# Raw weights of the next layer loaded in pieces between stores, and sixteen expert blocks a round with one load of their numbers

## The chip, the cores and the metric

The kernel runs on one core of a Trainium2 chip. Its engines work side by side, each through its own queue in order: TensorE (PE; its weight loads are PEld), VectorE (DVE), ScalarE (ACT), GpSimd (POOL) and SyncE (SP), which only starts transfers. They wait for each other by semaphores, and 16 DMA engines move the data. The metric is the device time of one execution in microseconds, taken as the median of several runs.

## The reference

Two transformer layers over 32 x 64 tokens of width 256. The first has cross attention and then a mixture of 32 experts, of which each token takes the six best; the second has linear attention and a feed-forward block with 4-bit weights. The change lies in the experts of the first layer and in the loading of the second layer's weights:

```python
    def _L0_ffn_ref(hidden_states, gate_w, wg, wu, wd, sg, su, sd):
        ...
        scores = jax.nn.sigmoid(x @ gate_w)
        topk_w, topk_i = jax.lax.top_k(scores, TOP_K)
        topk_w = topk_w / (jnp.sum(topk_w, axis=-1, keepdims=True) + 1e-20)
        combine = jnp.sum(jax.nn.one_hot(topk_i, N_EXP, dtype=topk_w.dtype) * topk_w[..., None], axis=1)
        g = jnp.einsum('td,edf->tef', x, wg)
        u = jnp.einsum('td,edf->tef', x, wu)
        act = jax.nn.silu(g) * u
        routed = jnp.einsum('tef,efd,te->td', act, wd, combine)
        ...
    x = x + jnp.tanh(g_xattn[0]) * _L0_xattn_ref(_layernorm(x, axis=-1), ctx_2048, ctx_2048)
    x = x + jnp.tanh(g_ffn[0]) * _L0_ffn_ref(_layernorm(x, axis=-1), L0_ffn_gate_w, ...)
    x = x + jnp.tanh(g_xattn[1]) * _L1_xattn_ref(_layernorm(x, axis=-1), ctx_2048, L1_xattn_Wq, ...)
    x = x + jnp.tanh(g_ffn[1]) * _L1_ffn_ref(_layernorm(x, axis=-1), L1_ffn_w_up_q, ...)
```

## The kernel before

The stages follow each other with a barrier of all engines between them: attention of layer 0 (`head_attention`), the router and the shared expert (`route`), the routed experts (`experts`), the preparing of layer 1's weights beside the adding up of the experts' results (`transposed_norm`), and then layer 1.

`route` sorts the token-expert pairs by expert into blocks of 128 slots. Each expert's last block may be partly empty; 127 blocks (`BLOCKS`) are the most that can occur, and all of them are worked off. Slots that are not filled name token 0. `plan.token` holds the token of each slot, `plan.expert` the number of each block's expert, with four zeros ahead of it.

`experts` runs one block after the other through the engines. POOL gathers the 128 tokens of block b (L1087) into one of four buffers `xg`, as soon as TensorE has turned the block four earlier. TensorE transposes them (`turn_x`, L1124), VectorE copies them out (`lift_x`, L1175), TensorE multiplies by the expert's gate and up weights (`up`, L1133), ScalarE takes the SiLU (L1159), VectorE multiplies (L1181), TensorE transposes again (`turn_hidden`, L1141), VectorE copies out (L1187), TensorE multiplies by the down weights (`down`, L1148), ScalarE copies the result (`y`, L1165), and SP stores it (L1097) from one of four buffers.

The order on each engine is written out by `pipelined`: in every step each stage works on the block that its lag gives, so TensorE does `up` of block b, `turn_x` of b + 2, `down` of b - 4 and `turn_hidden` of b - 1. It writes the first steps and the last ones as straight code and the steps between as a loop of one round each. On TensorE a round holds eight blocks. Which weights `up` and `down` take is a number in a register; at the first block of a round one instruction loads the numbers of twelve blocks (eight, and the four before them, which `down` still has to do) from `plan.expert` (L1110). VectorE also computes the six columns of the combining weights (`weigh`, L1194 to L1200) in its first six steps.

`raw_weights` holds the buffers of layer 1's weights, 3.4 MB, and a function that starts their 13 transfers (L1252, L1255). SP calls it first thing in `experts`, ahead of the stores. They are used in the stage after `experts`.

Of the kernel before, what the change touches and what calls it, by code (L numbers as in the profile page):

```python
# [8 lines left out]
I32 = mybir.dt.int32  # L9
# [4 lines left out]
P = 128  # L14
# [3 lines left out]
KT = D // P  # L18
# [3 lines left out]
BLOCKS = TOK * TOP // P + EXPERTS - 1  # L22
# [19 lines left out]
def pipelined(eng, n, unroll, stages):  # L42


    most = max(lag for lag, _ in stages)
    head = -(-(most + 2) // unroll) * unroll
    trips = max(0, (n - head) // unroll)
    if trips < 2:
        head, trips = n + most, 0
    for k in range(head):  # L50
        for lag, f in stages:
            if 0 <= k - lag < n:
                f(k - lag, (k - lag) % unroll)
    if trips:
        with eng.Fori(0, trips) as it:
            for r in range(unroll):
                for lag, f in stages:
                    f(it * unroll + (head + r - lag), (head + r - lag) % unroll)
        for k in range(head + trips * unroll, n + most):
            for lag, f in stages:  # L60
                if 0 <= k - lag < n:
                    f(k - lag, (k - lag) % unroll)
# [614 lines left out]
def plan_tensors(nc, ctx):  # L677

    sb, _ = scope(nc, ctx, "right")
    plan = Core()
    plan.comb = sb("comb", [P, NT, EXPERTS])
    plan.key = sb("key", [P, NT, EXPERTS])
    plan.top = sb("top", [P, NT, 8])
    plan.slot = sb("slot", [P, NT, 8], I32)
    plan.token = sb("token_of", [P, P], I32)
    plan.expert = sb("expert_of", [1, P + 4], I32)
    plan.weight = sb("weight_of", [P, TOP, NT])
    return plan  # L690


def route(nc, c, i, w, plan, xn_dram, lent):
# [4 lines left out]
    with ExitStack() as ctx:  # L698
        sb, sem = scope(nc, ctx)
# [33 lines left out]
        pad_ready, one_more, sig_ready, best_ready, cut_ready = (  # L733
            sem("pad_ready"), sem("one_more"), sem("sig_ready"), sem("best_ready"), sem("cut_ready"))
# [15 lines left out]
        expert_row = c.ps[0:1, 6, 0:P]  # L750
# [202 lines left out]
        def _(dve):  # L953
            nc.vector.memset(sig[:, :, EXPERTS:], -1.0).then_inc(pad_ready, 1)
            nc.vector.memset(ends[:, :, 0:LEFT], 0.0).then_inc(pad_ready, 1)
            nc.vector.memset(plan.expert[:, 0:4], 0)
            def choose(ch):
                if ch == 0:
                    dve.wait_ge(pad_ready, 2)
# [89 lines left out]
                    add(1 if t == 6 else 2)  # L1049
            nc.vector.tensor_scalar(plan.slot[:, :, :].rearrange("p t k -> p (t k)"), flat, 1.0, 0.0, ALU.subtract, ALU.max)  # L1050
            dve.wait_ge(expert_turned, 1)
            nc.vector.tensor_copy(plan.expert[:, 4:], expert_row)
            dve.wait_ge(tabled, NT)
            nc.vector.tensor_copy(plan.token[:, :], table)
            add(3)


def experts(nc, c, w, plan, xn_dram, y_dram, layer1_load):


    with ExitStack() as ctx:
        sb, sem = scope(nc, ctx)
        RING = 4
# [6 lines left out]
        part = sb("part", [P, 2, NT, EXPERTS])  # L1070
# [19 lines left out]

        @block.sync
        def _(sp):
            layer1_load(sp)

            def store(b, r):
                sp.wait_ge(y_ready, b + 1)
                sp.dma_start(y_dram[bass.ds(b * P, P), :], y[:, r, :]).then_inc(stored[r], 16)  # L1097

            pipelined(sp, BLOCKS, RING, [(0, store)])
            for r in range(RING):  # L1100
                sp.wait_ge(stored[r], 16 * len(range(r, BLOCKS, RING)))

        @block.tensor
        def _(pe):
            pe.wait_ge(w.loaded, 16 * w.LOADS)
            ROUND, experts_of = 8, []

            def up_expert(b, r):
                if r == 0:
                    _, experts_of[:] = nc.values_load_multi_w_load_instructions(  # L1110
                        plan.expert[0:1, bass.ds(b, ROUND + 4)], engines=[mybir.EngineType.PE], min_val=0, max_val=EXPERTS - 1,
                        skip_runtime_bounds_check_because="route takes the minimum with the last expert")
                return experts_of[r + 4]

            def down_expert(b, r):
                behind = isinstance(b, int) and b >= BLOCKS // ROUND * ROUND + 4
                return experts_of[(r + 4) % ROUND + (ROUND if behind else 0)]

            def turn_x(b, r):
                pe.wait_ge(gathered[r % RING], 4 * (b - r % RING) + 16)  # L1120
                if past(b, 2):
                    pe.wait_ge(x_lifted, b - 1)
                for k in range(KT):
                    mm = nc.tensor.transpose(x_turn(r)[:, k, :], xg[:, r % RING, k * P:(k + 1) * P], c.ident[:, :])  # L1124
                mm.then_inc(x_turned, 1)

            def up(b, r):
                e = up_expert(b, r)
                pe.wait_ge(x_lifted, b + 1)
                if past(b, 2):  # L1130
                    pe.wait_ge(gated, b - 1)
                for k in range(KT):
                    mm = nc.tensor.matmul(gate_up(r), xt[:, r % RING, k, :], w.gate_up[:, bass.ds(e, 1), k, :].rearrange("p a f -> p (a f)"),  # L1133
                                          start=(k == 0), stop=(k == KT - 1))
                mm.then_inc(gu_ready, 1)

            def turn_hidden(b, r):
                pe.wait_ge(gated, b + 1)
                if past(b, 2):
                    pe.wait_ge(h_lifted, b - 1)  # L1140
                nc.tensor.transpose(h_turn(r), hidden[:, r % 2, :], c.ident[:, :]).then_inc(h_turned, 1)  # L1141

            def down(b, r):
                e = down_expert(b, r)
                pe.wait_ge(h_lifted, b + 1)
                if past(b, 2):
                    pe.wait_ge(y_ready, b - 1)
                nc.tensor.matmul(result(r), ht[:, r % RING, :], w.down[:, bass.ds(e, 1), :].rearrange("p a d -> p (a d)"),  # L1148
                                 start=True, stop=True).then_inc(down_done, 1)

            pipelined(pe, BLOCKS, ROUND, [(ROUND, up), (ROUND - 2, turn_x), (ROUND + 4, down), (ROUND + 1, turn_hidden)])
# [82 lines left out]
def raw_weights(nc, ctx, i):  # L1234

    sb, sem = scope(nc, ctx, "right")
    HT = HID // P
    w = Core()
    w.square = {n: sb("raw_" + n, [P, KT, D]) for n in ("Wq", "Wg", "Wo")}
    w.kv = sb("raw_Wkv", [P, 2 * KT, D])  # L1240
    w.up_q, w.up_scale = sb("up_q", [P, HT, D], I32), sb("up_scale", [P, HT, D // QBLOCK])
    w.down_q, w.down_scale = sb("down_q", [P, KT, HID], I32), sb("down_scale", [P, KT, HID // QBLOCK])
    w.up_a, w.down_a = sb("up_a", [P, KT, RANK]), sb("down_a", [P, HT, RANK])
    w.bg, w.b_up, w.b_down = sb("bg", [P, KT]), sb("b_up", [P, HT]), sb("b_down", [P, KT])
    w.loaded, w.LOADS = sem("layer1_loaded"), 13

    def load(sp):
        rows = lambda n: i["L1_" + n].rearrange("(a p) d -> p a d", p=P)
        for t, n in ((w.square["Wq"], "xattn_Wq"), (w.square["Wg"], "xattn_Wg"), (w.square["Wo"], "xattn_Wo"), (w.kv, "xattn_Wkv"),
                     (w.up_q, "ffn_w_up_q"), (w.up_scale, "ffn_w_up_scale"), (w.down_q, "ffn_w_down_q"),  # L1250
                     (w.down_scale, "ffn_w_down_scale"), (w.up_a, "ffn_w_up_lora_a"), (w.down_a, "ffn_w_down_lora_a")):
            sp.dma_start(t[:, :, :], rows(n)).then_inc(w.loaded, 16)  # L1252
        with nc.allow_non_contiguous_dma(reason="one bias per partition"):
            for t, n in ((w.bg, "xattn_bg"), (w.b_up, "ffn_b_up"), (w.b_down, "ffn_b_down")):
                sp.dma_start(t[:, :], i["L1_" + n].rearrange("(a p) -> p a", p=P)).then_inc(w.loaded, 16)  # L1255

    w.load, w.lowest = load, nc.sbuf_top
    return w
# [499 lines left out]
def flamingo(nc, i, out):  # L1758
    c = Core()
    with ExitStack() as ctx:  # L1760
        sb, _ = scope(nc, ctx)
# [15 lines left out]
        with ExitStack() as held:  # L1777
            plan = plan_tensors(nc, held)
            layer1 = raw_weights(nc, held, i)
            with ExitStack() as early:  # L1780
                w = expert_weights(nc, early)
                route(nc, c, i, w, plan, xn_dram, layer1.lowest)
                experts(nc, c, w, plan, xn_dram, y_dram, layer1.load)
            c.WH, c.WL = sb("WH", [P, 13, 512], F32R), sb("WL", [P, 13, 512], F32R)
            c.half_bg, c.b_up, c.gated_b_down = sb("half_bg", [P, KT]), sb("b_up1", [P, HID // P]), sb("gated_b_down", [P, KT])
            with ExitStack() as early:
                transposed_norm(nc, c, "xattn1_", prepare_weights(nc, early, c, i, layer1), combine_parts(nc, early, c, plan, y_dram))
# [29 lines left out]
```

## Time and profile before

| | us |
|---|---|
| median of three runs (894.37 to 896.35) | 894.9 |
| the profiled execution | 895.17 |
| its span, first to last instruction | 893.3 |
| TensorE busy in it | 669.3 |
| VectorE busy | 542.0 |
| ScalarE busy | 385.8 |
| POOL busy | 352.3 |

The span is what the profile shows; the execution's own time holds some 1.9 us around it. Busy shares are means over stages with different limits, so the rows further down come from the stage that the change touches. In the timeline a row gives the start, the busy time, the engine, the line of the code and the operation; the bracket gives how long the engine stood still before it and what ended that. A `q` behind an engine's name marks its sequencer, which waits, branches, loads registers or issues transfers while the engine itself is idle.

### The profile page before, as it was taken

The page shows a single profiled execution, that of the slowest core. Times are in us where ns is not written, and L with a number is a line of the kernel's source. Part 1 is how long each engine was busy: PE and PEld are TensorE (multiplying, and loading weights), DVE is VectorE, ACT ScalarE, POOL GpSimd, SP SyncE. Part 2 cuts the span into 40 slices and gives each one's busy share as a digit, 9 for nine tenths or more (in the row PEclk, how much of TensorE's full clock was granted, in tenths as well). Part 3 has the DMA queues.
Part 4 walks back from the last instruction along what each step waited for, and adds up shares of the span by engine and source line. Part 5 has one row for each costly group of instructions (what it writes and reads, how often), then busy time and mean ns, then how long its engine had stood idle before and what let it go on. Part 6 is the DMA issues. An engine that isn't in the chain of part 4 may idle for free. (4 is left out here: it accounts for less than half of the span.)

```text
span 893.3 us, 15644 instructions
## 1 busy us (share of the span) xinstructions
PE 669.3 (75%) x4249; PEld 472.3 (53%) x4250; DVE 542.0 (61%) x1365; ACT 385.8 (43%) x735; POOL 352.3 (39%) x456
## 2 busy tenths in 40 slices
PE   2799999966777388889888960221539799689997
PEld 1344444424555377778777750110327688467775
DVE  4768999866788665555555443544444377763443
ACT  2599999956335033343333340110123454352222
POOL 4724333004334365565555447777730222010000
PEclk9699999986799699999999985555557899979999
DMA  5313322203960556666666933333310000000001
GB/s 188 94 61 109 93 83 73 58 6 118 262 163 1 177 144 155 166 174 161 162 161 151 133 107 100 104 97 94 96 39 1 0 1 0 1 1 23 14 10 47
DMA packets 85050, 81.08 MB, mean 91 GB/s; under 512 B 30160, under 2 KB 75040, under 8 KB 85008
## 3 DMA queue, kind: packets, MB, share of 16 engines
q1 hardware_dynamic: 73376, 49.21, 18.1%
q0 software_dynamic: 11344, 31.34, 15.6%
q8 instruction: 22, 0.36, 0.2%
q14 instruction: 20, 0.16, 0.1%
q10 hardware_dynamic: 288, 0.00, 0.0%
HBM read 55.48 MB, written 25.03 MB: 90 GB/s over the span
## 5 line engine op out<-in xcount | busy, mean ns | idle before, releaser
L1087 POOL DMA_INDIRECT xg<-xn_dram,token_of x127 | 121.9, 960 | 94.0 <-PE ps L1124 87.3
L390 ACT ACTIVATE probs<-ps 128x1024 f32<-128x1024 f32 x128 | 129.2, 1022 | 10.3 <-PE ps L338 3.6
L1133 PE MATMUL ps<-gate_up_w,xt 128*128 x508 | 107.4, 335 | 16.3 <-DVE hidden L1181 15.7
L1218 POOL DMA_INDIRECT yk<-y_dram,slot x96 | 96.0, 1000 | 45.8 <-issue 28.1
L1175 DVE COPY xt<-ps 128x256 f32<-128x256 f32 x127 | 53.9, 425 | 77.8 <-PE ps L1124 77.7
L1133 PEld LDWEIGHTS ps<-gate_up_w,xt 128*128 128x128 f32 x508 | 81.5, 194 | 32.2 <-issue 22.3
L554 PE MATMUL ps<-ident,xattn_xn 128*128 128x128 f32 x32 | 8.7, 428 | 103.7 <-ACT xattn_xn L573 103.7
L352 PE MATMUL ps<-probs,vals 128*32 128x256 f32 x1024 | 81.8, 393 | 0.1
L338 PE MATMUL ps<-q,k_head 128*128 128x256 f16 x512 | 79.6, 280 | 1.7 <-ACT probs L390 0.9
L1227 DVE SCALAR_TENSOR_TENSOR X<-yk,weight_of,X 128x256 f32<-128x256 f32 x96 | 46.7, 486 | 56.3 <-DMA yk<-y_dram,slot 53.4
L1148 PE MATMUL ps<-down_w,ht 96*128 x254 | 76.6, 384 | 0.2 <-ACT y L1165 0.2
L1159 ACT ACTIVATE silu<-ps 128x96 f32<-128x96 f32 x127 | 31.9, 251 | 96.1 <-PE ps L1133 96.1
L338 PEld LDWEIGHTS ps<-q,k_head 128*128 128x128 f16 x512 | 41.3, 99 | 58.0 <-issue 45.4
L1165 ACT COPY y<-ps 128x256 f32<-128x256 f32 x127 | 47.3, 372 | 53.8 <-PE ps L1148 53.8
L554 PEld LDWEIGHTS ps<-ident,xattn_xn 128*128 128x128 f32 x32 | 6.3, 224 | 104.8 <-ACT xattn_xn L573 104.8
L1124 PE MATMUL ps<-ident,xg 128*128 128x128 f32 x254 | 50.3, 281 | 13.9 <-DMA xg<-xn_dram,token_of 13.7
L564 ACT ACTIVATE rstd<-stats,eps 128x4 f32<-128x4 f32 x12 | 3.6, 297 | 126.5 <-DVE stats L196 126.5
L1187 DVE COPY ht<-ps 96x128 f32<-96x128 f32 x127 | 36.4, 287 | 19.8 <-PE ps L1141 14.7
L1124 PEld LDWEIGHTS ps<-ident,xg 128*128 128x128 f32 x254 | 35.7, 144 | 19.5 <-DMA xg<-xn_dram,token_of 8.9
L1730 DVE CAST hh<-hid 128x512 fp32r<-128x512 f32 x32 | 13.7, 427 | 52.0 <-ACT hid L1707 51.9
L1707 ACT ACTIVATE hid<-ps,b_up 128x512 f32<-128x512 f32 x32 | 21.7, 690 | 50.7 <-PE ps L620 50.6
L290 POOL TENSOR_TENSOR split<-xn,inverse 128x256 f16<-128x256 f32 x16 | 14.5, 906 | 71.1 <-ACT inverse L382 64.3
(259 smaller groups left out, 1582.2 us busy)
## 6 DMA issues: line engine op xcount, KB each, us to landing
y_dram<-y SPq DMA_DIRECT2D x127, 128.0 KB
split_dram<-split SPq DMA_DIRECT2D x16, 256.0 KB, 2.1
k<-split_dram SPq DMA_DIRECT2D x64, 64.0 KB, 1.9
q<-split_dram SPq DMA_DIRECT2D x64, 64.0 KB, 1.9
gate_up_w<-L_ffn_wg SPq DMA_DIRECT2D x16, 192.0 KB, 4.4
gate_up_w<-L_ffn_wu SPq DMA_DIRECT2D x16, 192.0 KB, 5.0
down_w<-L_ffn_wd SPq DMA_DIRECT2D x8, 384.0 KB, 5.3
X<-x SPq DMA_DIRECT2D x4, 512.0 KB, 8.3
```

Source lines behind the costliest of these rows:

```text
L338: mm = nc.tensor.matmul(scores(w % 2)[:, h, k, :], k_head[:, r4, m, j, k * P:(k + 1) * P], q4[:, r4, j, :], start=(k == 0), stop=(k == KT ...
L352: mm = nc.tensor.matmul(mix(r)[32 * j:32 * j + 32, m // 2, :], vals[:, r4, k, m, j, :], probs[:, w - k + j // 2, j % 2, k, :], start=(m % ...
L390: nc.scalar.activation(probs[:, w, :, :, :], scores(w % 2), ACT.Exp, scale=ALPHA).then_inc(exped, 1)
L1087: pool.indirect_dma_start(out=xg[:, b % RING, :], out_offset=None, in_=xn_dram, in_offset=bass.IndirectOffsetOnAxis(ap=plan.token[:, b:b + ...
L1124: mm = nc.tensor.transpose(x_turn(r)[:, k, :], xg[:, r % RING, k * P:(k + 1) * P], c.ident[:, :])
L1133: mm = nc.tensor.matmul(gate_up(r), xt[:, r % RING, k, :], w.gate_up[:, bass.ds(e, 1), k, :].rearrange("p a f -> p (a f)"), start=(k == 0) ...
L1148: nc.tensor.matmul(result(r), ht[:, r % RING, :], w.down[:, bass.ds(e, 1), :].rearrange("p a d -> p (a d)"), start=True, stop=True).then_i ...
L1165: nc.scalar.copy(y[:, r, :], result(r)).then_inc(y_ready, 1)
L1175: nc.vector.tensor_copy(xt[:, r, :, :], x_turn(r)).then_inc(x_lifted, 1)
L1187: nc.vector.tensor_copy(ht[:, r, :], h_turn(r)).then_inc(h_lifted, 1)
L1218: pool.indirect_dma_start(out=yk[:, t % 2, k, :], out_offset=None, in_=y_dram, in_offset=bass.IndirectOffsetOnAxis(ap=plan.slot[:, t, k:k ...
L1227: nc.vector.scalar_tensor_tensor(out=c.X[:, t, :], in0=yk[:, t % 2, k, :], scalar=plan.weight[:, k, t:t + 1], in1=c.X[:, t, :], op0=ALU.mu ...
```

## The change

SP no longer starts layer 1's transfers ahead of the stores. It stores twelve blocks first and then starts one of 20 pieces ahead of every two stores, up to block 51; only then follows a loop. The four largest weights are cut into halves or quarters, so that no piece holds more than 256 KB. On TensorE a round has sixteen blocks, and one instruction loads the numbers of twenty blocks. `plan.expert` gets twenty places more, all of which are cleared.

```diff
-    plan.expert = sb("expert_of", [1, P + 4], I32)
+    plan.expert = sb("expert_of", [1, P + 20], I32)
...
-            nc.vector.memset(plan.expert[:, 0:4], 0)
+            nc.vector.memset(plan.expert[:, :], 0).then_inc(pad_ready, 1)
...
-            nc.vector.tensor_copy(plan.expert[:, 4:], expert_row)
+            dve.wait_ge(pad_ready, 3)
+            nc.vector.tensor_copy(plan.expert[:, 4:P + 4], expert_row)
...
-            layer1_load(sp)
-
             def store(b, r):
...
-            pipelined(sp, BLOCKS, RING, [(0, store)])
+            EARLY = 12
+            for b in range(EARLY):
+                store(b, b % RING)
+            for n in range(layer1.LOADS):
+                layer1.load(sp, n)
+                for b in (EARLY + 2 * n, EARLY + 2 * n + 1):
+                    store(b, b % RING)
+            behind = EARLY + 2 * layer1.LOADS
+            trips = (BLOCKS - behind) // RING
+            with sp.Fori(0, trips) as it:
+                for r in range(RING):
+                    store(it * RING + (behind + r), r)
+            for b in range(behind + RING * trips, BLOCKS):
+                store(b, b % RING)
...
-            ROUND, experts_of = 8, []
+            ROUND, experts_of = 16, []
...
-                behind = isinstance(b, int) and b >= BLOCKS // ROUND * ROUND + 4
+                behind = isinstance(b, int) and b >= BLOCKS // ROUND * ROUND + ROUND - 4
...
-    w.loaded, w.LOADS = sem("layer1_loaded"), 13
+    w.loaded, w.LOADS = sem("layer1_loaded"), 20
...
+        if n < 7:
+            t, name = whole[n]
+            sp.dma_start(t[:, :, :], rows(name)).then_inc(w.loaded, 16)
+        elif n < 10:
+            t, name = biases[n - 7]
+            with nc.allow_non_contiguous_dma(reason="one bias per partition"):
+                sp.dma_start(t[:, :], i["L1_" + name].rearrange("(a p) -> p a", p=P)).then_inc(w.loaded, 16)
+        elif n < 12:
+            half = slice(KT * (n - 10), KT * (n - 9))
+            sp.dma_start(w.kv[:, half, :], rows("xattn_Wkv")[:, half, :]).then_inc(w.loaded, 16)
+        elif n < 16:
+            part = slice(2 * (n - 12), 2 * (n - 11))
+            sp.dma_start(w.up_q[:, part, :], rows("ffn_w_up_q")[:, part, :]).then_inc(w.loaded, 16)
+        elif n < 20:
+            a, part = (n - 16) // 2, slice(512 * (n % 2), 512 * (n % 2) + 512)
+            sp.dma_start(w.down_q[:, a, part], rows("ffn_w_down_q")[:, a, part]).then_inc(w.loaded, 16)
```

`whole` and `biases` are tables of the tensors that are loaded as one piece, in the order Wq, Wg, Wo, the two scales, the two low-rank factors, and the three biases.

On SP, at the start of the experts stage, before (each row is one transfer or a run of equal ones; the names are the destination and the source):

```order
L1091 UNCONDITIONAL_BRANCH
L1252 DMA raw_Wq<-L_xattn_Wq 128x2x256
L1252 DMA raw_Wg<-L_xattn_Wg 128x2x256
L1252 DMA raw_Wo<-L_xattn_Wo 128x2x256
L1252 DMA raw_Wkv<-L_xattn_Wkv 128x4x256
L1252 DMA up_q<-L_ffn_w_up_q 128x8x256
L1252 DMA up_scale<-L_ffn_w_up_scale 128x8x4
L1252 DMA down_q<-L_ffn_w_down_q 128x2x1024
```

and the same place after the change:

```order
L1092 UNCONDITIONAL_BRANCH
L1096 DMA y_dram<-y 128x256 x12
L1269 DMA raw_Wq<-L_xattn_Wq 128x2x256
L1096 DMA y_dram<-y 128x256 x2
L1269 DMA raw_Wg<-L_xattn_Wg 128x2x256
L1096 DMA y_dram<-y 128x256 x2
L1269 DMA raw_Wo<-L_xattn_Wo 128x2x256
L1096 DMA y_dram<-y 128x256 x2
```

The weights moved from ahead of the first store to places between the stores of blocks 12 to 51.

On TensorE, between `turn_hidden` of block 7 and `up` of block 8, before (the loop begins here, with the load of the numbers):

```order
L1148 MATMUL ps<-down_w,ht 128x256
L1141 MATMUL ps<-ident,hidden 96x128
L55 UNCONDITIONAL_BRANCH
L55 ISA
L1110 TENSOR_LOAD expert_of
L1129 REGISTER_ALU
L1131 REGISTER_ALU
L1133 ISA
L1133 MATMUL ps<-gate_up_w,xt 128x192
```

and the same place after the change:

```order
L1160 MATMUL ps<-down_w,ht 128x256
L1153 MATMUL ps<-ident,hidden 96x128
L1145 ISA
L1145 MATMUL ps<-gate_up_w,xt 128x192
L1145 ISA
L1145 MATMUL ps<-gate_up_w,xt 128x192
```

Block 8 follows block 7 in straight code without a load. The loop now covers blocks 16 to 95 in five rounds (before: 8 to 111 in thirteen), and the loads stand at blocks 0, 16, 32, 48, 64, 80, 96 and 112; before there were sixteen, at every eighth block.

## Rows read from the trace of the kernel before

**Rows 1.** Busy time by stretch of the experts stage, the columns in the first row.

```profile
core 0: us, PE busy (x) PEld busy (x) DVE busy (x) ACT busy (x) POOL busy (x), PEclk, DMA share, GB/s
304.00:310.00 6.00, 1.35 (x4) 0.58 (x5) 2.93 (x6) 0.00 (x0) 1.85 (x3) 0.50 1.04 336
340.00:400.00 60.00, 55.31 (x347) 48.94 (x346) 33.52 (x116) 23.95 (x77) 36.65 (x39) 1.00 0.63 162
...
490.00:515.00 25.00, 21.77 (x116) 17.42 (x117) 11.10 (x38) 7.80 (x25) 10.02 (x11) 0.93 1.00 130
```

**Rows 2.** Timeline of all engines at the start of the experts stage.

```profile
298.94 0.37 SPq L1252 DMA_DIRECT2D raw_Wq<-L_xattn_Wq  x1
...
299.69 1.07 POOL L1087 DMA_INDIRECT xg<-xn_dram,token_of  x1 [5.53 <-POOLq L698]
...
301.07 0.97 POOL L1087 DMA_INDIRECT xg<-xn_dram,token_of  x1 [0.30 <-issue]
...
302.56 4.75 SPq L1252 DMA_DIRECT2D down_q<-L_ffn_w_down_q  x1
302.61 0.69 DVE L1200 TENSOR_REDUCE weight_of<-part 128x16 f32<-128x512 f32 x1
...
305.06 0.66 PE L1124 MATMUL ps<-ident,xg 128*128 128x128 f32 x2 [7.71 <-DMA xg<-xn_dram,token_of]
305.76 0.42 DVE L1175 COPY xt<-ps 128x256 f32<-128x256 f32 x1 [2.46 <-PE ps L1124]
...
308.81 0.69 PE L1124 MATMUL ps<-ident,xg 128*128 128x128 f32 x2 [3.08 <-DMA xg<-xn_dram,token_of]
309.53 0.42 DVE L1175 COPY xt<-ps 128x256 f32<-128x256 f32 x1 [1.24 <-PE ps L1124]
...
310.00 1.64 PE L1133 MATMUL ps<-gate_up_w,xt 128*128 x4 [0.51 <-DVE xt L1175]
...
312.11 0.42 DVE L1175 COPY xt<-ps 128x256 f32<-128x256 f32 x1
...
318.54 0.91 PE L1133 MATMUL ps<-gate_up_w,xt 128*128 x4
```

**Rows 3.** Timeline of TensorE: `up` around the borders of rounds.

```profile
322.89 0.81 PE L1133 MATMUL ps<-gate_up_w,xt 128*128 x4
...
325.25 0.91 PE L1133 MATMUL ps<-gate_up_w,xt 128*128 x4 [0.79 <-DVE hidden L1181]
...
326.77 0.81 PE L1133 MATMUL ps<-gate_up_w,xt 128*128 x4
...
335.27 0.81 PE L1133 MATMUL ps<-gate_up_w,xt 128*128 x4
...
475.82 0.81 PE L1133 MATMUL ps<-gate_up_w,xt 128*128 x4
...
478.59 0.91 PE L1133 MATMUL ps<-gate_up_w,xt 128*128 x4 [1.19 <-DVE hidden L1181]
```

**Rows 4.** The line of the load: durations in ns, least, median, most; starts.

```profile
L1110 PEldq TENSOR_LOAD <-expert_of x16: 853/1103/1288, 308.8 to 506.5; - x16
```

**Rows 5.** The line of the gather: from issue to landing.

```profile
DMA to landing us min/median/max: 2.9/3.2/7.1
```

**Rows 6.** Timelines of TensorE, POOL and ScalarE near the end of the stage.

```profile
479.34 0.38 PE L1124 MATMUL ps<-ident,xg 128*128 128x128 f32 x2
...
480.00 0.95 POOL L1087 DMA_INDIRECT xg<-xn_dram,token_of  x1 [1.92 <-PE ps L1124]
...
491.38 0.48 PE L1124 MATMUL ps<-ident,xg 128*128 128x128 f32 x2 [1.96 <-DMA xg<-xn_dram,token_of]
...
521.59 0.37 ACT L1165 COPY y<-ps 128x256 f32<-128x256 f32 x1 [0.54 <-PE ps L1148]
```

**Rows 7.** Branches of TensorE's loops, the attention loop's return, and the page's instruction fetches.

```profile
L55 PEldq COMPARE_BRANCH  x25: 76/208/237, 105.1 to 878.9; - x25
...
105.49 0.33 PEld L338 LDWEIGHTS ps<-q,k_head 128*128 128x128 f16 x4 [0.41 <-issue]
...
q8 instruction: 22, 0.36, 0.2%
```

More of the change, by code:

```diff
@@ L1055, in _, with experts @@
             add(3)
-def experts(nc, c, w, plan, xn_dram, y_dram, layer1_load):
+def experts(nc, c, w, plan, xn_dram, y_dram, layer1):
     with ExitStack() as ctx:
@@ L1244, in raw_weights, with load @@
     w.bg, w.b_up, w.b_down = sb("bg", [P, KT]), sb("b_up", [P, HT]), sb("b_down", [P, KT])
-    w.loaded, w.LOADS = sem("layer1_loaded"), 13
-    def load(sp):
+    w.loaded, w.LOADS = sem("layer1_loaded"), 20
+    def load(sp, n):
         rows = lambda n: i["L1_" + n].rearrange("(a p) d -> p a d", p=P)
[L1249 to L1255, printed above, removed]
+        whole = ((w.square["Wq"], "xattn_Wq"), (w.square["Wg"], "xattn_Wg"), (w.square["Wo"], "xattn_Wo"),
+                 (w.up_scale, "ffn_w_up_scale"), (w.down_scale, "ffn_w_down_scale"), (w.up_a, "ffn_w_up_lora_a"),
+                 (w.down_a, "ffn_w_down_lora_a"))
+        biases = ((w.bg, "xattn_bg"), (w.b_up, "ffn_b_up"), (w.b_down, "ffn_b_down"))
+        if n < 7:
[14 more added lines that the diff above has]
+            sp.dma_start(w.down_q[:, a, part], rows("ffn_w_down_q")[:, a, part]).then_inc(w.loaded, 16)
     w.load, w.lowest = load, nc.sbuf_top
@@ L1782, in flamingo @@
                 route(nc, c, i, w, plan, xn_dram, layer1.lowest)
-                experts(nc, c, w, plan, xn_dram, y_dram, layer1.load)
+                experts(nc, c, w, plan, xn_dram, y_dram, layer1)
             c.WH, c.WL = sb("WH", [P, 13, 512], F32R), sb("WL", [P, 13, 512], F32R)
```

## Prediction

> **What bounds the kernel now.** I read the busy time by stretch first, then the timeline of the experts stage around its start, at the round borders and at its end, and last the rows of the single instructions there. The change touches only the experts stage, 298.9 to about 522 us [rows 2, 6] of the 893.3 us span; later stages start when it ends, so a microsecond saved there is one saved in the whole, if the chain inside the stage is cut where it binds. Three different things bind in turn.
>
> From 299 to 318 us VectorE does. It works off six `weigh` steps between the lifts of the first blocks. It stands still twice: 2.46 us ahead of the first `lift_x` and 1.24 us ahead of the second; from the third on (312.11) it never waits [rows 2]. Both waits lead to TensorE, and TensorE waits for the gathers of the first two blocks: issued at 299.69 and 301.07, used at 305.06 and 308.81, so 5.4 and 7.7 us later [rows 2]. The median gather lands after 3.2 us [rows 5]. What stands beside the slow ones is SP's load of 3.4 MB of raw weights, from 298.94 on; the DMA engines are full (share 1.04, 336 GB/s) between 304 and 310 [rows 1].
>
> From 318.5 to 480 us TensorE does: 92% busy, granted clock 1.00 (2.4 GHz), DMA share only 0.63 [rows 1]. Within a round a block takes 1.417 us: the starts of `up` at 326.77 and 335.27 lie six blocks apart [rows 3]. Every eight blocks a gap opens ahead of `up`: 2.36 us from start to start at block 8, 2.77 at block 104 [rows 3]. There TensorE's queue waits for one load of twelve numbers (853 to 1288 ns, median 1103) [rows 4].
>
> From about 485 us the gathers do: DMA share 1.00 at only 130 GB/s [rows 1], and `turn_x` waits for its gather, 1.96 us at 491.38 [rows 6]. The reference's routing for these inputs fills 110 of the 127 blocks; the last 17 gather one row 128 times.
>
> **Part 1, the start.** The weights leave SP's queue there. The first gather then lands at 299.69 + 3.2 = 302.9, its two turns take 0.66 us, and VectorE, done with its second `weigh` at about 303.3, waits some 0.3 us instead of 2.46. The second lands at 304.3 and is turned by 305.0, while VectorE comes for it at 306.1: no wait instead of 1.24. That is 3.70 - 0.3 = **3.4 us**. What is late next is VectorE itself, and TensorE's cover has to hold: `up` of block 0 started 1.19 us after the second turn [rows 2], so now at about 305.5 (305.8 with a longer load); with 1.64 us for `up` and 0.65 for the turn at the low clock, block 2 is turned by 308.2, and VectorE comes for it at 312.11 - 3.4 = 308.7. So the longer load at block 0 is hidden by 0.5 us. Bounds for this part: 0 (were the gathers slow for another reason) and 3.7.
>
> **Part 2, the weights between the stores.** 20 pieces, one for two blocks, so in 2.83 us. Thirteen hold 256 KB; at 336 GB/s [rows 1] one takes 0.78 us of the DMA engines, which raises their share from 0.63 to about 0.63 + 0.78 / 2.83 = 0.91. Queued behind a piece are two stores on SP, which ScalarE needs only four blocks later, and beside it runs a gather. A gather is issued 0.66 us after the start of the turn that frees its buffer (479.34, 480.00) [rows 6], and its block is turned four blocks (5.66 us) after that: 5.0 us for a landing that takes 3.2 in the median [rows 5]. A piece would add at most its own 0.78 us, so I take **0**. Bounds: 0, and 2.7 us for each large piece, if its gather took the 7.7 us of the start. SP's longest issue of a weight took 4.75 us, with 1 MB in one transfer behind 2.3 MB of others [rows 2]; that is less than the four blocks that the stores have.
>
> **Part 3, the rounds.** The chain runs from `up` of block 4 (318.54, the first after VectorE lets go) to `up` of block 104 (478.59) [rows 2, 3]: 160.05 us for 100 blocks. 100 x 1.417 = 141.7 and 0.1 for a slower first step leave 18.25 us for thirteen loads, of blocks 8, 16, ..., 104. The one at block 8 stands in straight code ahead of the loop: 2.36 - 1.42 = 0.94, and 0.10 more in the block after it (325.25 to 326.77), 1.04 us. The other twelve take 17.2 us, 1.43 each; they follow the loop's branch (208 ns [rows 7]), which starts the load later against the last matmuls. After the change the loads stand at 16 (entry, straight), 32, 48, 64, 80 (behind the branch) and 96 (behind the loop, straight): 2 x 1.04 + 4 x 1.43 = 7.8 us. **10.45 us** go.
>
> Each of the six that stay takes twenty numbers instead of twelve, and the trace has no load of another size. From below a longer load costs nothing more; no row excludes that. From above the time goes by the number in full: 1103 x 8 / 12 = 0.74 us more. Nothing in the rows is nearer to the one than to the other: the spread of equal loads, 0.43 us, shows that latency outside the count has a large part, so I take the middle, 0.37 us, **2.2 us** for six (0 to 4.4). The loads at 112 and 120 lie in the last stretch, where the gathers bind: the one removed at 120 gives 0 (at most 1.3, its own gap), the longer one at 112 costs 0 (at most 0.7).
>
> **Part 4, the rest.** The clearing of `expert_of` is 144 numbers longer, and one more wait is met long before; both lie ahead of the stage, the clearing is one instruction that was there already, and they cost 0. The chain of the last stretch, from the gather of block 110 (480.00) on, moves as a whole.
>
> **Sum.** Against its own 895.17 us (span 893.3, and 1.9 around it): 3.4 + 10.45 - 2.2 = 11.65 us, 883.5. The profiled execution lies 0.27 above the median of 894.9, so the median forecast is **883.2 us**.
>
> **The rivals.**
> 1. *The start doesn't move* (the change doesn't do what it says there): the first gathers may be slow because they are the first, not because of the weights. Then 8.25 us remain: 886.9. For it: the landings of 5.4 and 7.7 us belong to the first gathers as well as to the full DMA. Against: later gathers land in 2.9 us at best, 3.2 in the median, and the second is slower than the first. 8%.
> 2. *The longer loop is fetched anew at each branch.* Its body doubles, to 96 matmul instructions in the program. The page counts 22 fetches of instructions, 0.36 MB, in 0.2% of 16 engines' span [rows 7]: 0.002 x 16 x 893.3 / 22 = 1.3 us each, of 16 KB. With one or two fetches at each of four taken branches, 5.2 to 10.4 us come back: 888 to 894, about 891. Against: the attention loop, with 260 matmul instructions, jumped back at 105.1, and the next weights were loaded at 105.49 after 0.41 us idle [rows 7]. The Trainium skill speaks for it ("Runtime: NRT & Kernel Launch", Instruction fetch mechanics): a branch taken to a target outside the window held on chip stalls for a fetch. By that rule alone the time would be the 888 to 894 above; the row of the attention loop does not show such a stall. 6%.
> 3. *A number has a high price of its own.* If a number cost twice the 92 ns (1103 / 12) that bound it here, six loads would take 6 x 8 x 0.184 = 8.8 us more: 890. The row of twelve excludes it unless the time bends above twelve. The same section of the Trainium skill gives about 200 ns for each register that a load fills, even in bulk. By that estimate six loads would add 6 x 8 x 0.2 = 9.6 us and the time would be 890.9; the twelve would take 2.4 us, and the row has 1.10, so the trace does not agree. 2%.
> 4. *Slower: the pieces delay the gathers.* At the start a gather beside the weights took 5.4 and 7.7 us, 6.5 in the mean; where the wait allowed is 5.0, that is 1.5 us of TensorE idle for each of thirteen large pieces, 20 us, and the time is 903. It decides from 0.9 us a piece on, a landing of 5.9 us. For it: the share of 0.91. Against: at the start 3.4 MB were queued, here 0.26 at a time. 5%.
>
> **How the numbers follow.** The forecast has 77%, rival 1 8%, rival 2 6%, rival 3 2%, rival 4 5%, and 2% go to a mixed case near no change. Range of the forecast by its own bounds: 895.2 - 3.7 - 10.45 - 1.3 = 879.7 at best, and 895.2 - 3.4 - 10.45 + 4.4 + 0.7 = 886.5 at worst. To leave no more than 2 in 10 out I take 880.3 to 888.0, which holds rival 1 too. A measurement of this kernel tells 0.2% (1.8 us) from no change. Faster by more: 77 + 8 + 2 and most of rival 2, 91%. Within 0.2%: 3%. Slower: 6%.
>
> **What would show it.** Right: the first turn near 303, the second `lift_x` without a wait, `up` of block 4 near 315; no gap at blocks 8, 24, 40, 56, 72, 88, 104; a load between 1.1 and 1.8 us at the others; no wait for gathers between 335 and 400; the last stretch, from the gather of block 110 to the last copy of `y` (521.59 [rows 6]), as long as before (41.6 us). Wrong: a load above 2 us; idle TensorE without a load behind the branch; `turn_x` waiting for DMA in the blocks with pieces; a last stretch that grows, as the gathers of the empty blocks would then bind from an earlier block on.

## The result and the profile after

| | before | after |
|---|---|---|
| median of four runs each, same chip, us | 894.63 | 886.22 |
| lowest and highest, us | 893.98, 896.35 | 881.35, 887.21 |
| the profiled execution, us | 895.17 | 885.42 |
| its span, us | 893.3 | 883.3 |

The ratio is 0.9899, with a 95% interval of 0.9875 to 0.9924. The change is faster by 8.4 us. The forecast was 883.2 us, 11.7 us faster; the measured time is in its range, but 3.3 us of the forecast gain did not come.

The two profiled executions show where. The marks are the first gather, `up` of block 4, `up` of block 104, the gather of block 110 and the last copy of `y`, as in the prediction.

| stretch | before, us | after, us | difference | forecast |
|---|---|---|---|---|
| up to the first gather | 299.69 | 298.15 | -1.54 | 0 |
| first gather to `up` of block 4 | 18.85 | 15.06 | -3.79 | -3.4 |
| `up` of block 4 to `up` of block 104 | 160.06 | 155.69 | -4.37 | -8.25 |
| gather of block 110 to the last `y` | 41.60 | 41.68 | +0.08 | 0 |

The first line is chance: of the edit only the longer clearing of `expert_of` and one wait lie ahead of the stage, and in the profiles of this study the first gather lies anywhere from 298.15 to 300.41 us, both ends of which belong to the changed kernel. Without it the profiled difference is 8.2 us, which is what the medians say. The missing part sits in one line, the chain of TensorE between blocks 4 and 104: 3.9 us.

The timeline of after at the start of the experts stage, all engines. Each row gives start, busy time, engine, line, operation, and in the bracket the idle time before it and what ended it; L1136 is `turn_x`, L1187 `lift_x`, L1145 `up`, L1153 `turn_hidden`, L1193 the multiplication on VectorE, L1209 and L1212 parts of a `weigh`:

```profile
298.15 1.07 POOL L1088 DMA_INDIRECT xg<-xn_dram,token_of  x1 [5.53 <-POOLq L698]
...
301.15 0.66 PE L1136 MATMUL ps<-ident,xg 128*128 128x128 f32 x2 [5.34 <-DMA xg<-xn_dram,token_of]
301.85 0.42 DVE L1187 COPY xt<-ps 128x256 f32<-128x256 f32 x1
...
302.33 0.69 PE L1136 MATMUL ps<-ident,xg 128*128 128x128 f32 x2 [0.52 <-DMA xg<-xn_dram,token_of]
...
304.32 0.41 DVE L1187 COPY xt<-ps 128x256 f32<-128x256 f32 x1
...
307.82 1.44 PE L1145 MATMUL ps<-gate_up_w,xt 128*128 x4
...
310.19 0.32 PE L1153 MATMUL ps<-ident,hidden 128*96 128x128 f32 x1 [0.71 <-DVE hidden L1193]
...
310.77 0.75 DVE L1209 SCALAR_TENSOR_TENSOR part<-part,gate,comb 128x512 f32<-128x512 f32 x1
...
311.55 0.69 DVE L1212 TENSOR_REDUCE weight_of<-part 128x16 f32<-128x512 f32 x1
...
312.68 0.24 DVE L1193 TENSOR_TENSOR hidden<-silu,ps 128x96 f32<-128x96 f32 x1
...
312.98 0.45 PE L1153 MATMUL ps<-ident,hidden 128*96 128x128 f32 x1 [1.46 <-DVE hidden L1193]
...
313.22 1.61 PE L1145 MATMUL ps<-gate_up_w,xt 128*128 x4
...
316.11 1.49 PE L1145 MATMUL ps<-gate_up_w,xt 128*128 x4
...
321.93 0.81 PE L1145 MATMUL ps<-gate_up_w,xt 128*128 x4
```

Against [rows 2], the gathers now land 3.0 and 2.8 us after their issue (298.15 to 301.15, 299.53 to 302.33), and both `lift_x` carry no bracket: VectorE no longer waits for TensorE. `up` of block 4, at 313.22, comes 3.79 us sooner after the first gather. But it takes 1.61 us where it took 0.91 [rows 2], and the one after it 1.49 instead of 0.81. The busy times by stretch tell why (columns: stretch, its length, busy time and count on PE, PEld, DVE, ACT, POOL, then granted clock, DMA share, GB/s), again of after:

```profile
309.00:313.00 4.00, 1.83 (x11) 1.18 (x10) 3.93 (x11) 0.50 (x2) 2.46 (x3) 0.93 0.24 71
313.00:319.00 6.00, 6.00 (x20) 5.15 (x21) 2.00 (x7) 0.96 (x4) 1.66 (x2) 0.50 0.22 66
340.00:400.00 60.00, 56.84 (x358) 50.30 (x357) 34.48 (x118) 24.55 (x80) 37.44 (x40) 1.00 0.80 226
480.00:505.00 25.00, 21.34 (x116) 17.60 (x116) 10.97 (x39) 7.88 (x26) 10.21 (x11) 0.93 0.88 129
```

Between 309 and 313 us TensorE is busy for 1.83 of 4.00 us; VectorE is busy for 3.93 of them. Then, from 313 to 319, TensorE is busy all the time, but at a granted clock of 0.50, which is 1.2 GHz. The clock had come up to 1.00 at 309.1, fell back at 312.5 and rose again at 319.3. Before, it rose at 314.2, once, and stayed up to 491.7. In after, blocks 5, 6 and 7 followed their predecessors after 2.89, 2.77 and 1.63 us; before, after 1.51, 1.42 and 1.42. That is 2.94 us, the larger part of what is missing.

The waits ahead of the fall are not new. Before, TensorE stood for VectorE at the same two `turn_hidden`, with the clock already at 1.00; TensorE of before, with `up` of block 2 in the first row:

```profile
313.78 1.00 PE L1133 MATMUL ps<-gate_up_w,xt 128*128 x4
...
315.54 0.32 PE L1141 MATMUL ps<-ident,hidden 128*96 128x128 f32 x1 [0.53 <-DVE hidden L1181]
...
318.34 0.31 PE L1141 MATMUL ps<-ident,hidden 128*96 128x128 f32 x1 [1.46 <-DVE hidden L1181]
```

The second wait is 1.46 us in both kernels. The first has grown from 0.53 to 0.71 us, and `up` of block 2, which took 1.00 us at 313.78 before and saw the clock rise, took 1.44 at 307.82 in after and was nearly over at the rise. So after the rise TensorE had less to do ahead of the long wait than it had before the change.

The third row answers to the second of [rows 1]: the DMA share rose from 0.63 to 0.80 and the traffic from 162 to 226 GB/s, and TensorE is busier, not less. The last row, ten microseconds ahead of its partner in [rows 1], moves 129 GB/s, about the 130 of before, at a share of 0.88 instead of 1.00.

TensorE of after around block 32 (the first branch back in its loop), with `up` of block 24 in the first row, and then the line of the load (L1122) with least, median and most in ns:

```profile
346.17 0.81 PE L1145 MATMUL ps<-gate_up_w,xt 128*128 x4
...
353.25 0.81 PE L1145 MATMUL ps<-gate_up_w,xt 128*128 x4
...
354.83 0.81 PE L1145 MATMUL ps<-gate_up_w,xt 128*128 x4
...
356.25 0.81 PE L1145 MATMUL ps<-gate_up_w,xt 128*128 x4
...
359.37 0.91 PE L1145 MATMUL ps<-gate_up_w,xt 128*128 x4 [1.55 <-issue]
```

```profile
L1122 PEldq TENSOR_LOAD <-expert_of x8: 1361/1537/1651, 302.3 to 481.3; - x8
```

The gap at block 24 is gone (1.41 us from block 23's `up` at 344.76). Block 32 comes 3.12 us after block 31, the gaps of the six loads from block 16 to 96 being 2.90 to 3.43 us. The median load takes 1537 ns, 434 more than the 1103 of [rows 4]. The step from 353.25 to 354.83 is 0.16 us too long; it is block 30, and the only place among the pieces' blocks where TensorE lost anything that can be read.

The page of after counts the instruction fetches:

```profile
q8 instruction: 25, 0.41, 0.2%
```

22 had been there before [rows 7], so there are three more in all, not one or two at each branch.

### The profile page after: what moved, and what is told of

Same layout as the page of the kernel before. It is cut to its first block and busy times, and to the rows that moved or that the text cites. A ratio compares the mean times of both kernels' runs of the same rounds, so it can differ in the third digit from the quotient of the medians.

```text
span 883.3 us, 15412 instructions
## 1 busy us (share of the span) xinstructions
PE 667.7 (76%) x4249; PEld 472.2 (53%) x4250; DVE 540.0 (61%) x1365; ACT 384.8 (44%) x735; POOL 354.6 (40%) x456
## 5 line engine op out<-in xcount | busy, mean ns | idle before, releaser
L1145 PE MATMUL ps<-gate_up_w,xt 128*128 x508 | 108.9, 339 | 11.0 <-issue 7.4
L1145 PEld LDWEIGHTS ps<-gate_up_w,xt 128*128 128x128 f32 x508 | 83.6, 198 | 24.8 <-issue 14.6
L1187 DVE COPY xt<-ps 128x256 f32<-128x256 f32 x127 | 53.9, 424 | 68.7 <-PE ps L1136 68.6
L1136 PE MATMUL ps<-ident,xg 128*128 128x128 f32 x254 | 50.9, 283 | 8.9 <-DMA xg<-xn_dram,token_of 8.7
L1136 PEld LDWEIGHTS ps<-ident,xg 128*128 128x128 f32 x254 | 35.9, 146 | 15.2 <-DMA xg<-xn_dram,token_of 6.8
```

What stands on the lines that cost most here:

```text
L1187: nc.vector.tensor_copy(xt[:, r, :, :], x_turn(r)).then_inc(x_lifted, 1)
```

## The experiments

Times are medians; the run of before that shares the chip stands beside each.

| run | median, us | before, us | ratio (95%) | blocks 4 to 104, us |
|---|---|---|---|---|
| before | | | | 160.06 |
| after | 886.22 | 894.63 | 0.9899 (0.9875 to 0.9924) | 155.69 |
| pieces alone | 891.83 | 895.11 | 0.9966 (0.9955 to 0.9976) | 162.50 |
| rounds of sixteen alone | 889.20 | 895.11 | 0.9929 (0.9908 to 0.9949) | 155.24 |
| loads of twenty, rounds of eight | 903.01 | 895.11 | 1.0095 (1.0074 to 1.0115) | 170.65 |
| after, TensorE kept at work | 882.99 | 895.11 | 0.9864 (0.9847 to 0.9880) | 152.38 |
| after, two `weigh` earlier | 882.14 | 894.37 | 0.9852 (0.9827 to 0.9877) | 154.94 |
| after, rounds of 24 | 886.10 | 894.37 | 0.9907 (0.9883 to 0.9932) | 155.59 |
| both of the last two | 884.60 | 894.37 | 0.9897 (0.9870 to 0.9924) | 154.14 |
| after once more | 886.13 | 894.37 | 0.9903 (0.9879 to 0.9927) | 154.26 |

**The pieces alone.** The changed kernel with its old rounds:

```diff
-            ROUND, experts_of = 16, []
+            ROUND, experts_of = 8, []
```

> The weights in pieces between the stores, with rounds of eight blocks and twelve numbers a load, as before. My theory (the clock): the start gains 3.8 us up to the fifth block, and the sixth to eighth block give about 2.9 back where TensorE's granted clock falls to 0.50 behind its wait for VectorE; so 893.7 us with the fall, 890.8 without it. Theory of contention: the pieces make TensorE wait for gathers in blocks 12 to 51, so its blocks there take more than 1.42 us between the loads, and the time is 893.7 or above even where the clock does not fall. If the fall of the clock belongs to the longer round, this run has none: 890.8.

It was 3.3 us faster. The profile has the start of after to the hundredth (15.06 us from the first gather to block 4), and the fall with it. Busy times by stretch of this run:

```profile
310.00:314.60 4.60, 2.89 (x13) 2.23 (x12) 4.46 (x11) 0.50 (x2) 2.53 (x3) 0.87 0.28 86
314.60:321.00 6.40, 5.92 (x20) 5.05 (x21) 2.50 (x10) 0.87 (x3) 1.80 (x3) 0.50 0.20 63
```

Blocks 5, 6 and 7 follow after 2.89, 2.77 and 1.65 us. So the fall belongs to the earlier start, not to the longer rounds or loads. The blocks beside the pieces show no wait for a gather. The median is below the 893.7 expected with the fall; the profiled execution was the slowest of its nine (894.26), so the others may have had a shorter fall or none. What their clock did at this place no profile shows.

**The rounds alone.** Weights ahead of the stores as before, rounds of sixteen with loads of twenty:

```diff
-            ROUND, experts_of = 8, []
+            ROUND, experts_of = 16, []
...
-                behind = isinstance(b, int) and b >= BLOCKS // ROUND * ROUND + 4
+                behind = isinstance(b, int) and b >= BLOCKS // ROUND * ROUND + ROUND - 4
```

> Sixteen blocks a round with one load of twenty numbers; the weights stay ahead of the stores, as before. My theory: the thirteen loads between block 4 and block 104 (18.25 us) become six (10.9 us with 1.53 us a load), 7.4 us less: 887.3 us; the start is that of the kernel before (18.9 us from the first gather to the fifth block) and the clock does not fall in blocks 4 to 7. If the longer round brings the fall of the clock, blocks 5 to 7 take 2.8 us here too and the time is 890.

5.9 us came where 7.4 were expected. The start is the slow one of before (19.14 us) and there is no fall in it. But there is one elsewhere, behind the load of block 80. TensorE in this run:

```profile
432.53 0.81 PE L1134 MATMUL ps<-gate_up_w,xt 128*128 x4
...
435.89 1.54 PE L1134 MATMUL ps<-gate_up_w,xt 128*128 x4 [1.78 <-issue]
...
438.72 1.17 PE L1134 MATMUL ps<-gate_up_w,xt 128*128 x4
...
440.49 0.81 PE L1134 MATMUL ps<-gate_up_w,xt 128*128 x4
```

The granted clock is 0.50 from 436.0 to 439.4. Blocks 81 and 82 come after 2.83 and 1.77 us instead of 1.51 and 1.42, 1.7 us in all, about what is missing.

**The price of the longer load.** The kernel before, with loads of twenty numbers of which twelve are used:

```diff
-                        plan.expert[0:1, bass.ds(b, ROUND + 4)]
+                        plan.expert[0:1, bass.ds(b, ROUND + 12)]
```

> The kernel before, whose sixteen loads each take twenty numbers instead of twelve, with rounds of eight. If the price of a load goes by its numbers, each takes 1.53 us instead of 1.10 and thirteen of them lie in TensorE's path: 5.6 us more, 900.2 us. If the loads of the changed kernel are long for another reason (the longer loop, the transfers beside them), they stay at 1.1 us and the time at 894.6.

It was 7.9 us slower. The line of the load in this run, and TensorE at block 40:

```profile
L1111 PEldq TENSOR_LOAD <-expert_of x16: 1367/1628/2029, 308.2 to 516.3; - x16
```

```profile
375.51 0.81 PE L1134 MATMUL ps<-gate_up_w,xt 128*128 x4
...
379.00 1.61 PE L1134 MATMUL ps<-gate_up_w,xt 128*128 x4 [1.92 <-issue]
...
381.91 1.10 PE L1134 MATMUL ps<-gate_up_w,xt 128*128 x4
...
383.61 0.81 PE L1134 MATMUL ps<-gate_up_w,xt 128*128 x4
```

The median grew from 1103 to 1628 ns, and the usual gap at a round's border from 2.72 to 3.25 us: 0.53 us for eight numbers. Between blocks 4 and 104 this kernel lost 10.6 us in its profile: thirteen loads at 0.53 make 6.9, and two falls of the clock, behind the loads of blocks 40 and 88, cost 1.7 us each.

**TensorE kept at work.** The changed kernel, with transposes of the unit matrix into a bank of PSUM (the memory of TensorE's results) that is not yet in use, ahead of `turn_hidden` of blocks 1 and 2. They add work whose result nobody reads, at the two places where TensorE stood for VectorE:

```diff
+                for _ in range({1: 4, 2: 10}.get(b, 0) if isinstance(b, int) else 0):
+                    nc.tensor.transpose(c.ps[:, 6, 0:P], c.ident[:, :], c.ident[:, :])
```

> The changed kernel, with 4 and 10 more transposes of the identity on TensorE ahead of its waits for VectorE in the second and third block; nothing reads what they write. My theory: TensorE then does not stand still there, its clock stays at 1.00, and blocks 5 to 7 take 1.42 us instead of 2.89, 2.77 and 1.63: 2.9 us less than the changed kernel in its profiled execution, and the times of its executions lie closer together, near 882 to 883. If the fall of the clock is chance or comes from the other engines, it stays, and the time is the changed kernel's, 886.2, or a little more.

Its median was 12.1 us faster than before, where the changed kernel gains 8.2 to 8.4, each against its own run of before; the intervals of the ratios just touch (this one ends at 0.9880, those begin at 0.9875 and 0.9879). Busy times by stretch of this run:

```profile
309.00:313.00 4.00, 3.87 (x25) 3.41 (x25) 3.90 (x9) 0.50 (x2) 2.61 (x3) 0.87 0.34 98
313.00:319.00 6.00, 5.67 (x37) 4.93 (x36) 4.06 (x16) 1.87 (x6) 3.27 (x4) 1.00 0.31 80
```

TensorE is busy for 3.87 of the 4.00 us, and the next six run at 1.00 with 37 matmul rows instead of 20. Blocks 5, 6 and 7 follow after 1.51, 1.42 and 1.42 us. TensorE did more work and got through blocks 4 to 104 3.3 us sooner, so it was not the length of the work that cost the 2.94 us but the clock at which it ran. The profiled execution as a whole (886.08 us) was still the slowest of its five and no faster than that of after (885.42): its last stretch took 43.05 us instead of 41.68, and what follows the last `y` 373.26 instead of 371.46. Neither place is part of the edit.

**Two `weigh` earlier.** The other way to the same end: take away what TensorE waits for. Two of the six `weigh` steps move from VectorE's first blocks into `route`, with a buffer that is free there:

```diff
+            part = either[:, 0:2 * NT * EXPERTS].rearrange("p (n t e) -> p n t e", n=2, t=NT)
+            for k in range(2):
+                nc.vector.tensor_tensor(part[:, k, :, :], key[:, :, :], top[:, :, k:k + 1].to_broadcast([P, NT, EXPERTS]),
+                                        ALU.is_equal).then_inc(weighed, 1)
...
-                if not isinstance(k, int) or k >= TOP:
+                if not isinstance(k, int) or k >= TOP - 2:
```

> The changed kernel, with two of VectorE's six weigh steps moved ahead of its last wait in the router's stage, where it stands still for 4.1 us; the other four stay. My theory (VectorE binds the start, and its wait makes TensorE's clock fall): the fifth block comes 13 to 14 us after the first gather instead of 15.06, the clock does not fall in blocks 4 to 7 (2.9 us), and the time is about 881.7 us. If the fall of the clock has nothing to do with VectorE's steps, it stays, and the time is 885 us. If the two steps delay the end of the router's stage, its barrier comes up to 4 us later and the time is 886 or above.

882.14 us is the lowest median of all, 4.0 us below the changed kernel on the same chip, and its slowest run (882.78) is ahead of the fastest of the changed kernel on that chip (884.96). Busy times by stretch:

```profile
305.00:310.00 5.00, 4.21 (x15) 4.03 (x16) 4.32 (x10) 0.50 (x2) 3.54 (x4) 0.51 0.33 91
310.00:314.00 4.00, 4.00 (x27) 3.61 (x26) 2.78 (x12) 1.12 (x4) 3.09 (x4) 1.00 0.27 86
314.00:319.00 5.00, 5.00 (x34) 4.45 (x33) 2.86 (x11) 2.12 (x7) 3.48 (x5) 1.00 0.59 185
```

From 310 to 319 TensorE does not stand still, VectorE has time to spare, and the clock stays. From the first gather to block 4 it now takes 12.02 us instead of 15.06. Of the 3.0 us there and the 2.9 of the fall, 1.7 were given back in this profile by a fall at blocks 65 and 66, behind the load of block 64.

**Rounds of 24.** The changed kernel with 28 numbers a load, alone and with the two `weigh` earlier:

```diff
-            ROUND, experts_of = 16, []
+            ROUND, experts_of = 24, []
```

> The changed kernel with rounds of 24 blocks and 28 numbers a load. By 55 to 65 ns a number a load takes 2.0 to 2.1 us; between block 4 and block 104 four loads stand instead of six, 4 x 2.45 = 9.8 us instead of 10.9: 885.1 us. If a longer standstill of TensorE behind a load also lets its clock fall (as once in the run with longer rounds and twice in the run with twenty numbers a load), 1.7 us come back at each load after which it falls: up to 892 us with four. If the longer loop were fetched anew at its branch, the two back edges would show idle TensorE without a load.

> Both of the last two: two weigh steps in the router's stage, and rounds of 24 blocks. If both parts stand by themselves, the time is that of the run with the moved steps less what the longer round gives: 880.6 us without falls of the clock behind the loads, up to 887 us with four.

Two loads fewer brought nothing: 886.10 against 886.13, and 884.60 against 882.14. The line of the load and TensorE at block 48, of the first of them:

```profile
L1122 PEldq TENSOR_LOAD <-expert_of x6: 1936/2152/2637, 302.5 to 496.3; - x6
```

```profile
377.42 0.81 PE L1145 MATMUL ps<-gate_up_w,xt 128*128 x4
...
381.27 1.64 PE L1145 MATMUL ps<-gate_up_w,xt 128*128 x4 [2.28 <-issue]
...
384.21 0.95 PE L1145 MATMUL ps<-gate_up_w,xt 128*128 x4
...
385.76 0.49 PE L1145 MATMUL ps<-gate_up_w,xt 128*128 x2
```

The load has grown to 2152 ns, and `up` behind it runs at the low clock. Of this run's four loads from block 24 to 96 two are followed by such a fall; with the `weigh` steps moved, one of four. The gaps themselves did shrink: the four of the first run come to 9.8 us, where the six of after come to 10.9. But the two falls cost 3.2 us, and among the pieces one `turn_x` waited for its gather. The same happened once in the other run. TensorE of the first, and then of the second:

```profile
337.62 0.44 PE L1136 MATMUL ps<-ident,xg 128*128 128x128 f32 x2 [0.57 <-DMA xg<-xn_dram,token_of]
```

```profile
367.42 0.44 PE L1146 MATMUL ps<-ident,xg 128*128 128x128 f32 x2 [0.78 <-DMA xg<-xn_dram,token_of]
```

The blocks there came 0.8 and 1.0 us late.

In the first run the start is without a fall, though no `weigh` was moved. TensorE there, with `up` of block 2 in the first row and then the two waits:

```profile
308.53 1.24 PE L1145 MATMUL ps<-gate_up_w,xt 128*128 x4
...
310.43 0.32 PE L1153 MATMUL ps<-ident,hidden 128*96 128x128 f32 x1 [0.44 <-DVE hidden L1193]
...
313.23 0.31 PE L1153 MATMUL ps<-ident,hidden 128*96 128x128 f32 x1 [1.46 <-DVE hidden L1193]
```

The load of 28 starts `up` of block 0 later (6.34 us after the first gather, 5.89 in after), the first wait is 0.44 us, and the clock stays. It is not the length of that wait that sorts the profiles. The same rows of the rounds alone, which had no fall there:

```profile
313.21 0.82 PE L1134 MATMUL ps<-gate_up_w,xt 128*128 x4
...
315.03 0.31 PE L1142 MATMUL ps<-ident,hidden 128*96 128x128 f32 x1 [0.79 <-DVE hidden L1182]
...
317.82 0.31 PE L1142 MATMUL ps<-ident,hidden 128*96 128x128 f32 x1 [1.46 <-DVE hidden L1182]
```

and the first two of the changed kernel once more (the last run below), which had one:

```profile
310.06 1.49 PE L1145 MATMUL ps<-gate_up_w,xt 128*128 x4
...
312.51 0.32 PE L1153 MATMUL ps<-ident,hidden 128*96 128x128 f32 x1 [0.68 <-DVE hidden L1193]
```

A wait of 0.79 us left the clock alone, and one of 0.68 did not. What sorts the seven profiles that have both waits is how far TensorE had come when the clock rose. In the three that fell (after, the pieces alone, after once more) `up` of block 2 took 1.44, 1.60 and 1.49 us, so nearly all of it ran at the low clock and little was left between the rise and the long wait. In the four that did not (before, the rounds alone, loads of twenty, rounds of 24) it took 1.00, 0.82, 1.08 and 1.24 us. With TensorE kept at work it took 1.44 us too, and the clock stayed. No run moved the rise by itself, and each profile is of one execution: how often the changed kernel falls is not shown.

**After once more**, on the chip of the last three:

> The changed kernel as it is, beside the others on one chip, for a median of more executions: 886 us, between 881 and 888, with the clock at 0.50 in blocks 5 to 7 of the profiled execution or behind one of its loads. If the fall of the clock was chance, the profile has none and the time is 883.

886.13 us, the result repeated. In this profile the fall at the start is shorter, 0.50 from 315.0 to 318.4, and only block 5 is late, by 1.35 us; the chain from block 4 to 104 is 154.26 us accordingly.

## Why the prediction was right, and where it missed

**What bounds the kernel** held: three stretches with three limits. The one saved on VectorE and the one saved on TensorE added up, and the last, on gathers, moved as a whole: 41.60 and 41.68 us.

**Part 1, the start,** came as forecast: 3.79 against 3.4 us. The first two gathers land in 3.0 and 2.8 us once the weights are away, so they had been slow because of the weights; rival 1, that the first gathers are slow by themselves, is out. The longer load at block 0 was hidden, as forecast: the pieces alone, with the short one, start `up` of block 0 at 5.37 us after the first gather instead of 5.89, and block 4 at the same 15.06.

**The step that failed** is the sentence behind it, "What is late next is VectorE itself", which was taken to cost nothing more. VectorE was late next, and TensorE stood for it 0.71 and 1.46 us ahead of two `turn_hidden`. Nearly the same waits, 0.53 and 1.46 us, had left the clock alone before. Now it fell: 2.94 us in the profile of after, a cost that no term of the sum and no rival had. The run that fills the idle time keeps the clock up, though `up` of block 2 took the same 1.44 us there, and so do the two in which VectorE comes sooner; that makes TensorE's idle time behind the rise the shown cause, in one profile of each. Why nearly the same waits did no harm before is read from seven profiles and not tried: the clock then rose 0.4 us after `up` of block 2 had begun, and 1.3 us after it in after, with less of its work left ahead of the long wait. [Rows 2] held a hint: `up` takes 1.64 us at 310.00 and 0.91 at 318.54, so the clock of before rises on the way, in the middle of the stretch that Part 1 moves, and what TensorE does around that rise was not asked. The Trainium skill ("TensorE: Matmul & The Clock Gate", HAM oscillation — how this bites in real kernels) tells of a kernel whose TensorE waits for DMA between bursts, drops its clock in the wait and does the next burst at half rate, again and again. The trace here agrees in kind, with waits for VectorE (0.71 and 1.46 us) in the place of those for DMA, and with 1.3 to 3 us for each fall.

**Part 2, the pieces,** cost 0 but for 0.16 us at block 30. The share rose to 0.80 (0.84 between 372 and 394 us, where every piece is a large one), less than the 0.91 worked out, and gathers in four buffers stayed ahead. They do not always: the two runs with rounds of 24, of seven profiles with pieces, had one `turn_x` each that waited for its gather, 0.57 and 0.78 us, which the prediction names as a sign of being wrong. One late block in a run is far from rival 4 (903 us), which is out, and by the pieces alone with it.

**Part 3, the rounds,** had the right places and nearly the right sizes. The gaps at blocks 8, 24, 40 and so on are gone. The gaps of the six loads that stayed come to 10.9 us, of which 0.6 are the slower first step of each round, against 10.0 forecast. The term mis-sized is the price of eight more numbers: 0.37 us, the middle of the bounds, against 0.43 to 0.56 by the medians of the loads (1103, and 1537 to 1658 ns in the five kernels with twenty) and 0.51 by the gaps of after. The two terms, 2.94 and 0.9, and the 0.16 make 4.0 us, where 3.9 were missed between blocks 4 and 104.

**Rival 2**, a fetch at each branch: three more fetches in the whole run, and a gap at block 32 (3.12 us) that is no longer than the load and the branch make it. Even the rounds of 24 have only 27 fetches. The Trainium skill's rule ("Runtime: NRT & Kernel Launch", Instruction fetch mechanics) is that a taken branch to a target outside the window held on chip stalls for a fetch. No such stall is seen in a loop of 96 matmul instructions here, nor in the longer one of 144; whether their targets lay outside, no run shows. **Rival 3**, a high price for each number: loads of 12, 20 and 28 numbers took 1.04 to 1.10, 1.54 to 1.66, and 2.13 to 2.15 us in the median, so by estimate some 0.06 to 0.07 us a number on top of about 0.3 us. The figure of about 200 ns for each register, from the same section of the Trainium skill, does not agree with these loads, which read from a tile on the chip (`plan.expert`).

**The range** held since it was built on the bounds of the unknown terms; the fall was in none of them, and the room left for the load's price (0 to 0.74 us each) took it in. That the time lies inside is luck to this extent.

## What to carry to other kernels

When a change moves a stretch in which TensorE's clock rises or in which TensorE often stands still, ask what the engine does just behind the rise and give a fall of the clock a price of its own in the range: here two waits of 0.7 and 1.5 us, close behind the rise, cost 2.9 us, nearly the same waits with more work between them and the rise cost nothing, and filling them with idle transposes or moving the waited-for work earlier both kept the clock up. Price a longer load of registers by the number from a second size, and look for what stands behind it, since fewer and longer stops at a loop's border can give back what the saved loads bring. Transfers that nobody waits for soon are best kept away from the first gathers of a stage and laid between later ones where the DMA engines have room, though a gather can still come late there now and then.

## What the runs showed of the hardware

The clock also fell behind loads of registers in the middle of the stage. From block 8 to 104, no fall followed any of the 26 loads of twelve numbers (before, and pieces alone); four followed the 43 loads of twenty numbers, in six profiles; three followed the eight loads of 28. Each cost 1.5 to 1.7 us in the two blocks behind the load, which came for instance after 2.8 and 1.7 us where 1.5 and 1.4 are usual. The length of TensorE's stop alone does not decide it: in rounds of 24, block 72 came 4.31 us after block 71 and no fall followed, while block 48 with 3.86 us had one. What else decides was not tried; a few transposes ahead of each load might keep the clock up, and no run here shows it.

The last stretch, where the gathers bind, took 40.6 to 43.1 us in the ten profiles without any order by the edit. A comparison of two profiles carries this much from there alone, which is why the medians and not the profiles decide between the kernels.
